# Causal opening: the groups of tokens in the order 0, 3, 1, 2

**Profile.** How to read it: one execution, slowest core, us unless ns; L and a number is a source line. 1 busy time by engine, 2 the same in 40 slices (tenths; PEclk the granted TensorE clock), 3 DMA queues, 4 the chain that set the end, 5 groups by cost and what they waited for, 6 DMA issues and landing times. The chain is left out here.

```text
span 712.4 us, 15933 instructions; the slowest of 8 cores (703.3 to 712.4 us)
## 1 busy us (share of the span) xinstructions
PE 664.5 (93%) x5873; PEld 461.2 (65%) x5873; DVE 494.1 (69%) x1117; ACT 479.7 (67%) x1282; POOL 217.2 (30%) x160
## 2 busy tenths in 40 slices
PE   4998999999989989998999989999999898999997
PEld 1435888876644478887667966556555556676575
DVE  3896788775559858887667799878777202943853
ACT  1978988884378889987832575656666882654652
POOL 0896455221529513442143530000000001610600
PEclk9999999999999999999999999999999999888888
DMA  5602333334010033332000600000000000231210
GB/s 136 208 0 61 91 91 91 91 110 134 0 31 0 16 104 92 91 90 76 17 1 19 154 5 1 0 1 1 1 1 1 1 1 1 60 89 29 67 31 11
DMA packets 27308, 35.72 MB, mean 50 GB/s; under 512 B 8456, under 2 KB 15840, under 8 KB 26592
## 3 DMA queue, kind: packets, MB, share of 16 engines
q1 hardware_dynamic: 27232, 34.71, 17.4%
HBM read 14.58 MB, written 0.20 MB: 21 GB/s over the span
## 5 line engine op out<-in xcount | busy, mean ns | idle before, releaser
L1909 DVE TENSOR_REDUCE c_mparts<-c_ps 128x1 f32<-128x512 f32 (+2 forms) x192 | 115.0, 651 | 22.7 <-PE c_ps L2131 14.7
L2030 ACT ACTIVATE c_ks<-c_ps 128x768 f32<-128x768 f32 (+2 forms) x128 | 94.2, 772 | 47.8 <-PE c_ps L2153 38.7
L1101 ACT ACTIVATE sS<-ps,mx 128x128 f32<-128x128 f32 x304 | 107.2, 381 | 20.1 <-DVE mx L745 19.9
L558 POOL TENSOR_TENSOR ta<-qk,rc 128x1024 f32<-128x1024 f32 x32 | 75.6, 2362 | 109.2 <-DVE tb L389 92.6
L745 DVE TENSOR_REDUCE mx<-ps 128x4 f32<-128x512 f32 x76 | 49.1, 686 | 46.4 <-PE ps L1305 46.4
L1230 PE MATMUL ps<-wqkv,sS 128*128 128x512 f32 x152 | 75.0, 622 | 4.4 <-DMA qks<-in_k_scale 2.9
L2131 PE MATMUL c_ps<-c_kT,c_qmT 128*128 128x512 f32 (+2 forms) x192 | 76.1, 428 | 1.9 <-ACT c_kT L1970 0.7
L2153 PE MATMUL c_ps<-c_qT,c_kT 128*128 128x384 f32 (+2 forms) x256 | 68.9, 358 | 3.9 <-ACT c_ks L2030 2.0
L1101 ACT ACTIVATION_READ_ACCUMULATOR sS<-ps,mx 128x1 f32 x304 | 66.7, 219 | 0.0
L2153 PEld LDWEIGHTS c_ps<-c_qT,c_kT 128*128 128x128 f32 x256 | 45.1, 190 | 20.6 <-ACT c_ks L2030 16.7
L1230 PEld LDWEIGHTS ps<-wqkv,sS 128*128 128x128 f32 x152 | 27.8, 197 | 42.9 <-issue 38.6
(11 more groups left out here) (205 smaller groups left out, 1519.0 us busy)
## 6 DMA issues: line engine op xcount, KB each, us to landing
vs<-v SPq DMA_DIRECT2D x38, 256.0 KB, 2.4
ve<-v SPq DMA_DIRECT2D x76, 128.0 KB, 2.4
wqkv<-in_wqkv SPq DMA_DIRECT2D x4, 768.0 KB, 5.5
rc<-in_rope_cc SPq DMA_DIRECT2D x2, 1024.0 KB, 10.1
rs<-in_rope_s SPq DMA_DIRECT2D x2, 1024.0 KB, 13.0
w<-in_w SPq DMA_DIRECT2D x4, 341.0 KB
x_tok<-in_x SPq DMA_DIRECT2D x4, 256.0 KB, 8.3
ta<-in_local_mask SPq DMA_DIRECT2D x1, 1024.0 KB, 6.5
```

Of the source, the lines that this page charges most:

```text
L558: nc.gpsimd.tensor_tensor(by_head(ta[:, i % 2]), by_head(qk[:, i]), rc[:, i].rearrange("p z a d -> p z (a d)").rearrange("p z (o d) -> p z ...
L1101: nc.scalar.activation(prob[:, slot(i), s, :], ps[:, score_bank(i, z), j * P:(j + 1) * P], ACT.Exp, bias=mx[:, p, s:s + 1], accum_out=rsum ...
L1909: nc.vector.tensor_reduce(mparts[:, n % 2, HG * j + h, part:part + 1], ps[:, MAX_BANK[unit], 0:width], AX_X, ALU.max).then_inc(S["c_max"], 1)
L2030: nc.scalar.activation(pr[:, step % 4, 2 * pair:2 * pair + 2, off:], ps[:, room:room + 2, off:QW], ACT.Exp, scale=float(D2) ** -0.5).then_ ...
```

**Timings so far.**

| what | value |
|---|---|
| time, median of 3 runs | 708.42 us (708.24 to 709.56) |
| time of the profiled execution | 714.22 us |
| its span (slowest core, core 1) | 712.4 us |
| PE busy | 664.5 us (93%) |
| DVE busy | 494.1 us (69%) |
| ACT busy | 479.7 us (67%) |
| L1909 DVE maxima, x192 | 115.0 us, 651 ns each |
| L2030 ACT exponentials, x128 | 94.2 us, 772 ns each |
| granted clock of the cores, 0 to 7 | 0.973 0.970 0.992 0.997 0.994 0.997 0.969 0.972 |

**Computes.**

```python
def reference(x, ...):                                # x: (1, 2048, 128) f32
    x = x + 0.5 * ffn(layernorm(x), ...)              # two layers of local attention and GEGLU
    x = x + attn(layernorm(x), W_attn, b_attn, W_proj, b_proj)
    x = x + 0.5 * ffn(layernorm(x), ...)
    return x

def attn(x, W_attn, b_attn, W_proj, b_proj):          # 16 heads of 8 channels
    q, k, v = split(x @ W_attn + b_attn, 3)
    q, k = rope(heads(q)), rope(heads(k))             # max_wavelength 1250
    p = softmax(where(causal, q @ k.T / sqrt(8), min))
    return merge(p @ heads(v)) @ W_proj + b_proj
```

**Modification.**

`GO` becomes (0, 3, 1, 2): group 0, whose normalised tokens exist before the block begins, is projected first and group 3 second. The queries' parts are now made with the second group (`QUERIES`), and the rooms in `spare` and `y_tok` follow. `TURNS` sends the keys of group 0 for all four groups of heads ahead of the first maxima, then the keys of group 3 and the queries of the first group of heads; the rest is set between the maxima. VectorE's order of steps is changed: `low_parts(0)` and `low_parts(1)` are ahead of the maxima, and two `low_parts` are between them instead of three. The idle transposes are 24 instead of 38 at the end of the first `ffn_block`, 6 instead of 14 before the projections (and after the first turn), and 20 instead of 42 after them; the 20 ahead of the maxima stay.

```diff
--- before.py
+++ after.py
@@ -82,7 +82,7 @@
 
 
 
-GO = (3, 0, 1, 2)
+GO = (0, 3, 1, 2)
 LN_TILES = (range(4), range(4, NT), range(NT - 4, NT), range(OWN0, NT))
 LN_DONE = (4, NT, 2 * NT, 2 * NT + OWN)
 LN_POOL = range(8, NT)
@@ -1576,7 +1576,7 @@
                         turn(L + 1, g)
                 down(NGR - 1)
                 if which == 0 and l + 1 == DEPTH:
-                    keep_warm(nc, K, ps[:, 0, 0:P], 38)
+                    keep_warm(nc, K, ps[:, 0, 0:P], 24)
                 if l + 1 < DEPTH and NGR == 1:
                     turn(L + 1, 0)
 
@@ -1694,12 +1694,19 @@
 
 
 
-TURNS = ([("y", k, 0) for k in range(4)] + [turn for k in range(4) for turn in
-          [("k", k, 0), ("qm", 0, k)] + [("k", k, g) for g in range(1, NG)]])
-FIRST_TURN = [4 + 5 * k for k in range(NT // 4)]
-HIGH_BEFORE = {FIRST_TURN[0] + 2: (1,), FIRST_TURN[1]: (2,), FIRST_TURN[1] + 2: (3,)}
-LOW_AFTER = {3: 1, 8: 2, 14: 3}
-Q0 = [0] + [C] * (NT // 4 - 1)
+QUERIES = GO.index(NT // 4 - 1)
+TURNS = ([("y", k, 0) for k in range(4)] + [("k", 0, g) for g in range(NG)] + [("k", 1, 0), ("qm", 0, 0)]
+         + [turn for k in range(1, 4) for turn in [("k", k, g) for g in range(1, NG)] + [("qm", 0, k)]
+            + [("k", n, 0) for n in range(k + 1, min(k + 2, 4))]])
+AHEAD_OF_MAXIMA = TURNS.index(("qm", 0, 0)) + 1
+HIGH_BEFORE = {TURNS.index(("k", 0, 2)): (1,), AHEAD_OF_MAXIMA: (2,), AHEAD_OF_MAXIMA + 2: (3,)}
+LOW_AFTER = {1: 2, 7: 3}
+Q0 = [0 if k == QUERIES else C for k in range(NT // 4)]
+
+
+def lows(k):
+
+    return k + 1 + (k >= QUERIES)
 
 
 def causal_block(nc, K, S, dram, after):
@@ -1739,14 +1746,14 @@
 
         def rotated(room, k):
 
-            a = 0 if k == 0 else 2 * C * 4 + 4 * C * (k - 1)
+            a = sum(4 * (2 * C - Q0[m]) for m in range(k))
             return room[:, a:a + 4 * (2 * C - Q0[k])].rearrange("p (i n) -> p i n", i=4)
 
         def sine_room(k):
 
             if k == 3:
                 return spare[:, 2560:3072].rearrange("p (i n) -> p i n", i=4)
-            tiles = K.y[:, (0, 12, 8)[k]:(8, 16, 12)[k]].rearrange("p i c -> p (i c)")
+            tiles = K.y[:, (12, 0, 8)[k]:(16, 8, 12)[k]].rearrange("p i c -> p (i c)")
             return tiles.rearrange("p (i n) -> p i n", i=4)
         yT2 = sb("yT2", [P, 512])
         oT = yT2
@@ -1782,7 +1789,7 @@
 
         @block.gpsimd
         def _(pool):
-            pool.wait_ge(S["ln_y"], LN_VECTOR)
+            pool.wait_ge(S["ln_y"], LN_VECTOR - 4)
             nc.gpsimd.memset(qs[:, :, :, MROW:MROW + 2], 0.0).then_inc(S["c_zero"], 1)
             nc.gpsimd.memset(qs[:, :, :, MROW + 2:MROW + 3], 1.0).then_inc(S["c_zero"], 1)
             nc.gpsimd.memset(qs[:, :, :, MROW + 3:], 0.0).then_inc(S["c_zero"], 1)
@@ -1828,7 +1835,7 @@
 
                 g = GO[k]
                 dve.wait_ge(S["c_biased"], k + 1)
-                dve.wait_ge(S["c_tp"], 3 + k // 2)
+                dve.wait_ge(S["c_tp"], (2, 3, 4, 4)[k])
                 for a in range(2):
                     halves = rotated(spare, k).rearrange("p i (h a d) -> p i h a d", a=2, d=4)
                     nc.vector.tensor_tensor(
@@ -1850,7 +1857,7 @@
                 g = GO[k]
                 dve.wait_ge(S["c_hi"], k + 1)
                 for z, out in ((1, ks[:, 4 * g:4 * g + 4, :, 8:16]), (0, qs[:, :, :, 16:24])):
-                    if z or k == 0:
+                    if z or k == QUERIES:
                         nc.vector.tensor_tensor(out, slots(rotated(spare, k)[:, :, z * C - Q0[k]:(z + 1) * C - Q0[k]]),
                                                 slots(hi[:, :, z * C:(z + 1) * C].bitcast(F32)),
                                                 ALU.subtract).then_inc(S["c_lo"], 1)
@@ -1925,13 +1932,14 @@
             sine(0)
             biased(1)
             sine(1)
+            add_parts(0)
+            biased(2)
             nc.vector.tensor_copy(cmask[:, :, :], cmf[:, :, :]).then_inc(S["c_bias"], 1)
-            biased(2)
-            add_parts(0)
+            low_parts(0)
+            add_parts(1)
             sine(2)
-            add_parts(1)
-            low_parts(0)
             biased(3)
+            low_parts(1)
             sine(3)
             add_parts(2)
             add_parts(3)
@@ -1977,7 +1985,7 @@
 
                 four = slice(4 * GO[k], 4 * GO[k] + 4)
                 act.wait_ge(S["c_rot"], k + 1)
-                past(act, S["c_lo"], k + 1 if k else 0)
+                past(act, S["c_lo"], lows(k - 1) if k else 0)
                 past(act, S["c_ks"], 2 * k)
                 nc.scalar.copy(hi[:, :, Q0[k]:], rotated(spare, k)).then_inc(S["c_hi"], 1)
                 act.wait_ge(S["c_hi"], k + 1)
@@ -1986,7 +1994,7 @@
                 for a in range(2):
                     nc.scalar.copy(ks[:, four, :, 2 * D2 * a:2 * D2 * a + D2], slots(high[:, :, C:])
                                    ).then_inc(S["c_ks"], 1)
-                if k == 0:
+                if k == QUERIES:
                     for a in range(2):
                         nc.scalar.copy(qs[:, :, :, D2 * a:D2 * (a + 1)], slots(high[:, :, 0:C])).then_inc(S["c_qs"], 1)
 
@@ -2059,12 +2067,14 @@
                     if GO[k] < 2:
                         pe.wait_ge(S["ln_y_pool"], len(LN_POOL) + 4 * (GO[k] + 1))
                     else:
-                        pe.wait_ge(S["ln_y"], NT - len(LN_POOL) + (4 if k == 0 else 8))
+                        pe.wait_ge(S["ln_y"], NT - len(LN_POOL) + (4 if GO[k] == 3 else 8))
                 else:
 
-                    pe.wait_ge(S["c_ks"], 2 * (k + 1))
-                    pe.wait_ge(S["c_qs"], 2)
-                    pe.wait_ge(S["c_lo"], k + 2)
+                    parts = QUERIES if kind == "qm" else k
+                    pe.wait_ge(S["c_ks"], 2 * (parts + 1))
+                    if parts >= QUERIES:
+                        pe.wait_ge(S["c_qs"], 2)
+                    pe.wait_ge(S["c_lo"], lows(parts))
                     pe.wait_ge(S["c_zero"], 6)
                 for j in range(OWN if kind == "qm" else 4):
                     if kind == "y":
@@ -2089,14 +2099,16 @@
                                           start=True, stop=True)
                 mm.then_inc(S["c_qkv"], 1)
 
-            keep_warm(nc, K, ps[:, 5, 0:P], 14)
             turn_next(0)
+            keep_warm(nc, K, ps[:, 5, 0:P], 6)
+            pe.wait_ge(S["c_w"], 16)
+            project(0)
             turn_next(1)
-            pe.wait_ge(S["c_w"], 16)
-            for g in range(NT // 4):
-                project(g)
-                if g + 2 < 4:
-                    turn_next(g + 2)
+            turn_next(2)
+            project(1)
+            turn_next(3)
+            project(2)
+            project(3)
 
             def wait_free(held):
 
@@ -2196,20 +2208,25 @@
 
 
             quarter = MAX_BASE[1] // 4
-            keep_warm(nc, K, ps[:, 7, 0:P], 42)
-            turn_next(FIRST_TURN[0])
-            turn_next(FIRST_TURN[0] + 1)
+            for t in range(4, 4 + NG):
+                turn_next(t)
+            pe.wait_ge(S["c_biased"], 3)
+            pe.wait_ge(S["c_v"], 3)
+            keep_warm(nc, K, ps[:, 0, 0:P], 20)
+            for t in range(4 + NG, AHEAD_OF_MAXIMA):
+                turn_next(t)
             pe.wait_ge(S["c_bias"], 1)
             pe.wait_ge(S["c_biased"], NT // 4)
             pe.wait_ge(S["c_v"], NT // 4)
             keep_warm(nc, K, ps[:, 5, 0:P], 20)
-            for k, t in enumerate(FIRST_TURN):
-                pe.wait_ge(S["c_turned"], t + 1 + (k == 0))
-                turns = list(range(t + 1 + (k == 0), min(t + 6, len(TURNS))))
+            pe.wait_ge(S["c_turned"], AHEAD_OF_MAXIMA)
+            for k in range(NT // 4):
+                pe.wait_ge(S["c_turned"], TURNS.index(("k", k, 0)) + 1)
                 for n in range(quarter):
                     max_unit(quarter * k + n)
-                    if n % 2 and n // 2 < len(turns):
-                        turn_next(turns[n // 2])
+                    t = AHEAD_OF_MAXIMA + (quarter * k + n) // 2
+                    if n % 2 and t < len(TURNS):
+                        turn_next(t)
             pe.wait_ge(S["c_turned"], len(TURNS))
             for unit in range(MAX_BASE[1], MAX_BASE[1] + EARLY):
                 keep_warm(nc, K, ps[:, MISC, 0:P], 3)
```

**Forecast.** VectorE was taken to set the end of the opening, the only part that changes. Gains at the block boundary, first maximum and low parts were put at about 1.3 us, perhaps 0.1 more from later shifts: 707.0 us, range 705.4 to 708.9.

**After the run.** Run time went up by 0.67%.

| what | before | changed |
|---|---|---|
| time, median of 8 runs each | 709.67 us (706.59 to 712.63) | 714.06 us (711.10 to 717.49) |
| ratio | | 1.0067, 95% interval 1.0035 to 1.0099 |
| span of the profiled execution | 712.4 us | 714.9 us |
| spans of its eight cores | 703.3 to 712.4 us | 703.0 to 714.9 us |

The account below looks back on a forecast made before the run.

Parts of the forecast that it names:

- the count and width of the maxima don't change: Row maxima of the causal block: 33 take VectorE 19.82 us without a gap, 0.60 us each, in unchanged number and width.
- whatever the opening gives or takes reaches the end unchanged: Causal block: VectorE sets the opening's end, so once the maxima run, any gain or loss there passes through whole.
- the first maximum at 409.5: End of the opening: first maximum at about 409.5 instead of 410.07, some 0.6 us left of VectorE's 3.41 us idle.
- The queries' projection: Opening: the group with the queries, projected second, at about 396.4, still on the path to the first maximum.
- the tables at 10.3: Opening: the tables needed by the rotation land at about 394.9 instead of about 396.1.
- group 0's own bias add: Opening: first bias add may start near 392.4 instead of 395.85, as group 0 is projected while group 3 is normalised.
- The gain at the start of the block: Block boundary: with 24 idle transposes instead of 38, the block starts about 1.25 us earlier.
- its slower case: Opening: fewer idle transposes drop TensorE's clock, projections and turns double in part, about 710.5 us; slower by over 0.2%: 0.14.
- Two low parts between the maxima where three stood: Between the maxima: two low parts of 0.68 us each instead of three, gaining 0.7 us.

**Why the prediction was wrong.**

It said 707.0 us (705.4 to 708.9) from a gain of 1.3 us; measured were 714.06 us against 709.67, a ratio of 1.0067.

**The main cause.** The new order of the token groups costs in two places. In the opening the first maximum (TensorE's first product of the causal block's row maxima) comes 2.15 us later, in the mean of the cores, where the prediction had it 0.6 earlier. Behind the first 48 maxima it costs 1.5 us more, where the prediction had nothing. The first is the larger miss, and its causes are several; the second has one cause, shown alone both ways.

**The order of the key blocks (1.5 us).** The order of the token groups also orders the blocks of keys in the maxima of the other three groups of heads. With block 0 first, the first eight of each such group are 512 wide instead of 256 and 384. In TensorE's order the first score product stands behind a maximum whose bank is freed by VectorE's fifth reduction; five wide ones take 3.07 us, and TensorE waits for them: 1.28 us where its clock had been full, 0.86 us where it came there later from a stretch at the lower clock. From the end of the first maxima to the end of the causal block it takes 156.79 us instead of 155.27, 1.5 us on every core. Taking only the old order back for these maxima in the changed kernel gave 155.34; doing only the new order in the kernel before gave 156.83. The prediction had said that the count and width of the maxima don't change, and that whatever the opening gives or takes reaches the end unchanged. Count and widths are indeed the same taken together; what changed is which widths come first where the next stage waits. This step failed outright.

**The queries come second (2.15 us, with the clock).** The prediction put the first maximum at 409.5, 24.9 us behind the last products of the first part; it came at 28.2 us in the mean (28.2 to 29.1 in three executions with this opening; before 26.06).

- Up to the sum of the queries' rotation (+0.60 us, although the block starts 1.25 us earlier). The queries' projection was put at 11.8 us behind the last products; the bias add that follows it began at 12.4 to 14.1. VectorE takes the sines of group 0 first, and these waited for the tables on all eight cores: they began at 11.0 to 12.3 us, where the prediction had the tables at 10.3, 1.25 us earlier than before. On four cores the queries' bias add followed these sines without idle time. On two others (2 and 5) it waited 1.1 us longer for TensorE, whose clock had fallen in the projection before. That group 0's own bias add came early (8.4 to 10.2 us, predicted 7.8) was worth nothing.
- From that sum to the first maximum (8.35 us instead of 6.80). ScalarE now also copies group 0's keys for four groups of heads there, 0.58 us each. With the queries' copies put ahead of three of them it took 7.14 in the mean. On cores with the full clock it took 6.8 us in the old order, 7.8 in the new one, and 6.97 with the queries' copies ahead. So about 0.8 of the 1.55 us is the order of copies, and about 0.6 the lower clock at the turns (TensorE's transposes of the parts). The prediction named the query copies but no key copies ahead of them, and put the clock at nothing.
- VectorE was also held up by GpSimd. On core 2 a cast of 0.28 us (its time in the kernel before) took 1.39 us (402.03 to 403.42), while GpSimd ran its cosine product of 2.28 us from 400.99 to 403.27; the cast was as long on all eight cores. It stands shortly ahead of the queries' sum, with one low part between. The Trainium skill, "SBUF — State Buffer", section "Who interferes with whom", says that a cast in a two-port mode and a GpSimd instruction exclude each other, the later one waiting in full; the trace agrees within what it resolves, as the cast ends 0.15 us after the product. What it cost on the path, by the rows at most 0.7 us, since the sum needs that product in any case, wasn't tried.

**The fewer idle transposes.** The gain at the start of the block was read rightly: VectorE's first step came 3.37 us behind the last products instead of 4.62, 1.25 as predicted. It doesn't last. With the old order and only the fewer idle transposes, the block began 1.25 us earlier and yet the first maximum came at 26.34 us (before 26.06) and the time was 0.9995 of before (0.9973 to 1.0016), because TensorE's clock went to its lower level at the first turns (its transposes of keys and queries) on 7 cores and in the projections on 3. The prediction had the falling clock only in its slower case, at 710.5 us, and not in its sum; the runs show it as the ordinary case. In the changed kernel the clock fell on 7 cores at the turns and on 2 in the projections, and with the gaps filled by idle transposes the stretch from the rotated sum to the first maximum was 7.79 instead of 8.35 us.

**What was right.** Two low parts between the maxima where three stood: predicted 0.7 us, measured 1.0 (29.96 to 28.97). One low part delays the next step by 0.6 us; where the other 0.4 comes from no run shows.

**The sum.** Against the predicted -1.3 us the traces show +2.7: the first maximum is 2.15 us later instead of 0.6 earlier, the maxima give 1.0, the order of key blocks takes 1.5. The time shows 4.4; the other 1.7 us go with runs in which two cores had their clock at 0.81 over the last 100 us. That happens in the kernel before too (four cores in its profiled execution), and in none of the experiments' 50 executions of kernels with parts of the change, nor in the 44 of the kernel before beside them; whether the change makes it likelier wasn't settled.

**What to carry to other kernels.**

When a constant that orders the work is changed, look for every table derived from it: here one tuple set both which group is prepared first and in what order wide and narrow matmuls use the banks that the next stage waits for, far from the lines one looks at. A head start is worth only what its slowest companion allows; before counting it, write down for the path that ends last what the copying engine must do between its last input and the first consumer, with everything now placed ahead of it. And idle transposes that look like waste are to be priced with the clock they hold: taking them away gained 1.25 us at one wait and gave it back within 25 us.

**What the runs showed of the hardware.**

In the changed kernel the clock of TensorE fell on all eight cores near the end of the first maxima. On core 1 it fell at 434.7 us. In the 5.7 us before that, at the full clock, the profile shows TensorE 86% busy (4.88 us, 13 instructions), and these are maxima paced by VectorE at 0.60 us each, two of which TensorE does in 0.71 us when nothing holds it up. The higher share of the window from 432 to 439 us (6.50 of 7.00 us) lies mostly behind the fall, when each matmul takes longer. Four idle transposes behind every second of these maxima kept the clock at 1.00 on all eight cores. So part of the busy time of matmuls that wait for a bank is waiting. By the Trainium skill, "TensorE: Matmul & The Clock Gate", section "What's actually happening", the clock has the two levels of 1.2 and 2.4 GHz and goes by how busy the engine has been; the trace agrees for the opening, where the granted clock is 0.50 or 1.00 and nothing between. Later it shows one more: 0.81, held for the last 100 us on two cores of one die in the changed kernel while the die's other two kept 1.00, and on two cores of each die in the kernel before.

In the stretch behind the first maxima the low clock cost nothing, as VectorE was the slower: with and without it the first exponential came 4.83 us behind them. At the first key turns, where ScalarE's copies wait for TensorE, it cost: 8.15 us instead of 6.79 from the rotated sum to the first maximum, on cores of one execution of the kernel with the old order and fewer idle transposes.

Eight normalising steps of VectorE took 4.08 us instead of 2.14 when GpSimd's memsets were released four steps earlier and ran beside them. It was off the path here: they ended 8.5 us behind the last products, on four cores the bias add of group 0 followed them at once, and VectorE then still waited 1.9 to 2.9 us for the tables.
